# Message layers of a graph network: SyncE fetches the last of every 64 tiles row by row, GpSimd gathers the other 63

## The edit

The loops over iterations on SyncE, GpSimd and VectorE now take two iterations (64 tiles) a turn. GpSimd leaves out the last tile of the second one. SyncE loads the 128 source indices of that tile as one row (`row_idx`), reads them 16 at a time into registers, and issues one transfer of one row of `q_table` (256 bytes) for each into `rows_x`, in groups of 48, 48 and 32 between the loads of indices and edge features. VectorE adds seven tiles from `rows` and the eighth from `rows_x`. The functions `load_blocks` and `held` are as before.

```diff
--- before.py
+++ after.py
@@ -53,6 +53,10 @@
 KE = 3 * DE + 3
 WR = 64
 N_WE = 9
+RG = 16
+ROW_GROUPS = (48, 48, 32, 0)
+PAIRS = ITERS // 2
+ROWS_2 = 16 * (2 * H - 1)
 
 
 class Chain:
@@ -81,7 +85,7 @@
     return value if isinstance(value, int) else engine.snap(value)
 
 
-def build(nc, x, src_cols, dst_cols, dst_flat, dst_first, dst_last, edge_t, attn_l, attn_r,
+def build(nc, x, src_cols, src_rows, dst_cols, dst_flat, dst_first, dst_last, edge_t, attn_l, attn_r,
           w_ij, w_e, w_u, b_u, masks, out):
     ds = bass.ds
     ctx = ExitStack()
@@ -115,6 +119,8 @@
         relc = sb("relc", [PART, 2, K])
         idx = sb("idx", [PART, 2, K], I32)
         edge_f = sb("edge_f", [WR, 2, K, PART], BF16)
+        row_idx = sb("row_idx", [1, PART], I32)
+        rows_x = sb("rows_x", [PART, D])
         block_row = sb("block_row", [1, TILES + K], I32)
         hot_t = sb("hot_t", [PART, 2, 2, 2 * PART], BF16)
         iota_i = sb("iota_i", [PART, 2 * PART], I32)
@@ -287,6 +293,8 @@
 
         s_rows = [[sem(f"s_rows_{b}{h}") for h in range(2)] for b in range(2)]
         s_edge = [sem(f"s_edge{b}") for b in range(2)]
+        s_rowi = sem("s_rowi")
+        s_rowx = sem("s_rowx")
         s_relc = sem("s_relc")
         s_hot = sem("s_hot")
         s_t = sem("s_t")
@@ -412,22 +420,62 @@
                 sp.wait_ge(s_p3, n * PH + (PH + GU))
                 load_weights(n + 1)
 
+            row_regs = [sp.alloc_register(f"row{k}") for k in range(RG)]
+
             def edge(layer):
-                def load(i, first):
-                    g = held(sp, layer * ITERS + i)
-                    for b in range(2):
-                        if not first:
-                            for h in range(2):
-
-                                sp.wait_ge(s_rows[b][h], g * (16 * H))
-                        sp.dma_start(idx[:, b, :], src_cols[:, ds((i * 2 + b) * K, K)]).then_inc(s_idx[b], 16)
-                        if not first:
-
-                            sp.wait_ge(s_pre, g * 16 + (8 * b - 8))
-                        cols = ds((i * 2 + b) * (K * PART), K * PART)
-                        sp.dma_start(edge_f[0:3 * DE, b, :, :].rearrange("p t e -> p (t e)"), e_parts[:, cols]
-                                     ).then_inc(s_edge[b], 16)
-                iterations(sp, ITERS, load)
+                for u in range(GU):
+                    sp.wait_ge(s_qt[u], layer * (16 * GI) + 16 * (GI + 1))
+                hold_waits(sp, s_past[4])
+
+                def load(i, g, gp, odd, first, b):
+                    if not first:
+                        sp.wait_ge(s_rows[b][0], g * (16 * H))
+                        hold_waits(sp, s_past[4])
+                        if b == 0:
+                            sp.wait_ge(s_rows[b][1], g * (16 * H))
+                        elif odd:
+                            sp.wait_ge(s_rows[b][1], gp * ROWS_2 + 16 * H)
+                        else:
+                            sp.wait_ge(s_rows[b][1], gp * ROWS_2)
+                        hold_waits(sp, s_past[4])
+                    sp.dma_start(idx[:, b, :], src_cols[:, ds((i * 2 + b) * K, K)]).then_inc(s_idx[b], 16)
+                    if not first:
+                        sp.wait_ge(s_pre, g * 16 + (8 * b - 8))
+                        hold_waits(sp, s_past[4])
+                    cols = ds((i * 2 + b) * (K * PART), K * PART)
+                    sp.dma_start(edge_f[0:3 * DE, b, :, :].rearrange("p t e -> p (t e)"), e_parts[:, cols]
+                                 ).then_inc(s_edge[b], 16)
+
+                def some_rows(k0, n):
+                    for k in range(k0, k0 + n, RG):
+                        at = load_rows(sp, row_regs, row_idx, k)
+                        for j in range(RG):
+                            sp.dma_start(rows_x[k + j:k + j + 1, :], q_table[ds(at[j], 1), :]).then_inc(s_rowx, 16)
+
+                def body(j, first, last):
+                    gp = held(sp, layer * PAIRS + j)
+                    i, g = held(sp, j * 2), held(sp, gp * 2)
+                    load(i, g, gp, False, first, 1)
+                    sp.dma_start(row_idx[:, :], src_rows[:, ds(j * PART, PART)]).then_inc(s_rowi, 16)
+                    if not first:
+                        sp.wait_ge(s_add, g * 4)
+                        hold_waits(sp, s_past[4])
+                    sp.wait_ge(s_rowi, gp * 16 + 16)
+                    hold_waits(sp, s_past[4])
+                    i1, g1 = held(sp, i + 1), held(sp, g + 1)
+                    nxt = ((i1, g1, True, 0), (i1, g1, True, 1), (held(sp, i + 2), held(sp, g + 2), False, 0), None)
+                    k = 0
+                    for n, step in zip(ROW_GROUPS, nxt):
+                        some_rows(k, n)
+                        k += n
+                        if step is not None and not (last and not step[2]):
+                            load(step[0], step[1], gp, step[2], False, step[3])
+
+                load(0, held(sp, layer * ITERS), None, False, True, 0)
+                body(0, True, False)
+                with sp.Fori(1, PAIRS - 1) as j:
+                    body(j, False, False)
+                body(PAIRS - 1, False, True)
 
             phases(sp, node, edge)
 
@@ -495,8 +543,7 @@
                     pool.wait_ge(s_qt[u], layer * (16 * GI) + 16 * (GI + 1))
                 hold_waits(pool, s_past[0])
 
-                def gathers(i, first):
-                    g = held(pool, layer * ITERS + i)
+                def gathers(g, odd, first):
                     for b in range(2):
                         for h in range(2):
                             if h == 0:
@@ -506,8 +553,13 @@
                                 pool.wait_ge(s_add, held(pool, g * 4 + (2 * b + h - 3)))
                             if h == 0 or not first:
                                 hold_waits(pool, s_past[0])
-                            gather(rows, q_table, b, h * H, h * H + H, s_rows[b][h])
-                iterations(pool, ITERS, gathers)
+                            gather(rows, q_table, b, h * H, h * H + H - odd * b * h, s_rows[b][h])
+
+                def pair(j, first):
+                    g = held(pool, layer * ITERS + j * 2)
+                    gathers(g, 0, first)
+                    gathers(held(pool, g + 1), 1, False)
+                iterations(pool, PAIRS, pair)
 
             phases(pool, node, edge)
 
@@ -1293,7 +1345,7 @@
                     v.tensor_tensor(msg[:, q % 2, 2, :, :], m, msg[:, q % 2, 1, :, :], ALU.subtract
                                     ).then_inc(s_lo[q % 4], 1)
 
-                def halves(i, first):
+                def halves(i, gp, odd, first):
                     g = held(dve, layer * ITERS + i)
                     g32, g16, g4 = held(dve, g * 32), held(dve, g * 16), held(dve, g * 4)
                     r2 = held(dve, layer * (2 * ITERS + 1) + i * 2)
@@ -1314,9 +1366,17 @@
                                 accumulate(g32, q - 2, old, t, t + 1, start=first and q == 2)
                             prepare(q + 1, nxt, t, t + 1)
                         dve.wait_ge(s_pre, g16 + 4 * (q + 1))
-                        dve.wait_ge(s_rows[b][h], g * 128 + 128)
-                        v.tensor_tensor(pre_bank(q), rows[:, b, h * H:h * H + H, :], pre_bank(q), ALU.add
-                                        ).then_inc(s_add, 1)
+                        if q < 3:
+                            dve.wait_ge(s_rows[b][h], g * 128 + 128)
+                        else:
+                            dve.wait_ge(s_rows[b][h], gp * ROWS_2 + (ROWS_2 if odd else 16 * H))
+                        n = H - 1 if q == 3 and odd else H
+                        add = v.tensor_tensor(pre_bank(q)[:, 0:n, :], rows[:, b, h * H:h * H + n, :],
+                                              pre_bank(q)[:, 0:n, :], ALU.add)
+                        if n < H:
+                            dve.wait_ge(s_rowx, gp * (16 * PART) + 16 * PART)
+                            add = v.tensor_tensor(pre_bank(q)[:, n, :], rows_x[:, :], pre_bank(q)[:, n, :], ALU.add)
+                        add.then_inc(s_add, 1)
 
 
                 for u in range(GU):
@@ -1326,7 +1386,12 @@
                 nxt = load_blocks(dve, regs[:H], block_row, 0, H)
                 take(0, held(dve, layer * (2 * ITERS + 1)), 0)
                 prepare(0, nxt, 0, H)
-                iterations(dve, ITERS, halves)
+                def pair(j, first):
+                    gp = held(dve, layer * PAIRS + j)
+                    i = held(dve, j * 2)
+                    halves(i, gp, False, first)
+                    halves(held(dve, i + 1), gp, True, False)
+                iterations(dve, PAIRS, pair)
                 g4 = held(dve, layer * (4 * ITERS) + 4 * ITERS)
                 g32 = held(dve, layer * TILES + TILES)
                 rest(g4, -1)
@@ -1349,6 +1414,12 @@
 
 
     engine.sem_inc(past, 1)
+
+
+def load_rows(engine, regs, row_idx, at):
+
+    engine.load(regs, row_idx[0:1, at:at + RG])
```

(2 more changed lines are left out.)

## The computation

```python
def reference(x, src, dst, edge_attr_16, attn_l, attn_r, msg_w, msg_b, upd_w, upd_b):
    # N = 12500 nodes of 64 features, E = 212500 edges sorted by dst
    # 1: attention over edges (this is the first stage, not touched by the change)
    e = leaky_relu((x @ attn_l)[src] + (x @ attn_r)[dst], 0.2)
    ex = exp(e - segment_max(e, dst)[dst]); a = ex / segment_sum(ex, dst)[dst]
    x = layernorm(x + elu(segment_sum(x[src] * a[:, None], dst)))
    # 2: three message layers
    y = x
    for l in range(3):
        m_in = concatenate([y[dst], y[src], edge_attr_16], axis=1)
        m = relu(m_in @ msg_w[l] + msg_b[l])
        agg = segment_sum(m, dst)
        y = relu(concatenate([y, agg], axis=1) @ upd_w[l] + upd_b[l])
    return layernorm(x + y)
```

## The kernel as it stood

| | |
|---|---|
| time, median of 3 runs | 9010.29 us (9009.61 to 9038.52) |
| the profiled execution | 9015.15 us, span 9013.3 us |
| PE busy | 6906.8 us (77%) |
| POOL busy | 6481.6 us (72%) |
| DVE busy | 6381.2 us (71%) |
| ACT busy | 3131.0 us (35%) |
| mean granted clock of TensorE | 0.65 |
| chain that ended last | PE 34%, POOL 31%, issue 17%, DVE 11% |

### Profiler output for the unedited kernel

How to read it: one execution, slowest core, us unless ns; L and a number is a source line. 1 busy time by engine, 2 the same in 40 slices (tenths; PEclk the granted TensorE clock), 3 DMA queues, 4 the chain that set the end, 5 groups by cost and what they waited for, 6 DMA issues and landing times.

```text
span 9013.3 us, 305648 instructions
## 1 busy us (share of the span) xinstructions
PE 6906.8 (77%) x103650; PEld 5781.3 (64%) x103650; DVE 6381.2 (71%) x24634; ACT 3131.0 (35%) x7461; POOL 6481.6 (72%) x6813
## 2 busy tenths in 40 slices
PE   3545544544588899888888898988888898898887
PEld 2444444444477777777757777777766777777774
DVE  7777777777767666676667666666766666767776
ACT  3444444444233333333333333333333333333333
POOL 5777777777277777777747777777766777777773
PEclk8666666666566656666676656566767656656677
DMA  4222222222111111111111111111111111111111
GB/s 69 42 42 42 41 42 43 43 41 41 40 37 36 36 36 36 36 37 36 36 34 36 37 36 36 36 36 36 37 32 41 36 36 36 36 36 37 36 37 46
DMA packets 423383, 349.00 MB, mean 39 GB/s; under 512 B 243053, under 2 KB 301325, under 8 KB 423055
## 3 DMA queue, kind: packets, MB, share of 16 engines
q0 software_dynamic: 212992, 220.23, 12.5%
q1 hardware_dynamic: 210319, 127.86, 5.5%
HBM read 307.59 MB, written 40.00 MB: 39 GB/s over the span
## 4 chain that ended last, share of the span: by engine, by line
PE 34%; POOL 31%; issue 17%; DVE 11%; ACT 3%; DMA 2%; DVEq 2%; ACTq 0%; POOLq 0%; SPq 0%
POOL rows_raw L455 31%; PE ps L916 12%; PE ps L875 8%; PE ps L912 7%; PE ps L891 4%; ACT hot_t L677 3%; DVE ps L1318 2%; DVE shared L1271 2%; DVE agg_raw L1282 1%; DMA rows_raw<-x_ext,idx 1%; DVE shared L1270 1%; PE ps L827 1%; DVEq L1356 1%; PE ps L813 1%; PE ps L800 1%
## 5 line engine op out<-in xcount | busy, mean ns | idle before, releaser
L455 POOL DMA_INDIRECT rows_raw<-q_table,idx x4992 | 4738.3, 949 | 1549.3 <-issue 1502.7
L1282 DVE TENSOR_TENSOR agg_raw<-agg_raw,ps 128x128 f32 x4992 | 1411.0, 283 | 1484.4 <-PE ps L875 959.8
L916 PE MATMUL ps<-shared,hot_t 128*128 128x64 bf16 x29952 | 2301.2, 228 | 0.0
L912 PE MATMUL ps<-w_e,edge_f 51*128 51x64 bf16 x14976 | 1573.9, 224 | 780.8 <-ACT hot_t L677 773.5
L455 POOL DMA_INDIRECT rows_raw<-x_ext,idx x1664 | 1657.9, 996 | 582.1 <-issue 582.1
L875 PE MATMUL ps<-shared 128*128 128x64 bf16 x29952 | 1891.5, 230 | 18.1 <-DVE agg_raw L1282 17.0
L916 PEld LDWEIGHTS ps<-shared,hot_t 128*128 128x128 bf16 x29952 | 1567.8, 118 | 389.4
L875 PEld LDWEIGHTS ps<-shared 128*128 128x128 bf16 x29952 | 1713.4, 126 | 20.8 <-DVE agg_raw L1282 20.4
L677 ACT COPY hot_t<-ps 128x512 bf16<-128x512 bf16 x2496 | 1398.5, 590 | 853.5 <-PE ps L891 851.9
L912 PEld LDWEIGHTS ps<-w_e,edge_f 51*128 51x128 bf16 x14976 | 848.7, 109 | 1220.4 <-ACT hot_t L677 857.4
L1271 DVE TENSOR_SCALAR shared<-iota,relc 128x256 bf16<-128x256 bf16 x5016 | 1490.3, 297 | 0.0
(11 more groups left out here) (167 smaller groups left out, 4945.4 us busy)
## 6 DMA issues: line engine op xcount, KB each, us to landing
rows_raw<-q_table,idx POOLq DMA_INDIRECT x4992
edge_f<-e_parts SPq DMA_DIRECT2D x312, 192.0 KB
rows_raw<-x_ext,idx POOLq DMA_INDIRECT x1664
e_parts<-x_t_raw SPq DMA_DIRECT2D x104, 192.0 KB, 2.1
x_t_raw<-in_edge_t SPq DMA_DIRECT2D x104, 128.0 KB
q_table<-shared SPq DMA_DIRECT2D x75, 128.0 KB, 2.0
idx<-in_src_cols SPq DMA_DIRECT2D x416, 8.0 KB
x_ext<-xs_t SPq DMA_DIRECT2D x2, 1617.0 KB, 20.1
```

The lines of the kernel that those rows point to most:

```text
L455: nc.gpsimd.indirect_dma_start(dest[:, b, t, :], None, table, IndirectOffsetOnAxis(ap=idx[:, b, t:t + 1], axis=0)).then_inc(s, 16)
L912: nc.tensor.matmul(o, edge_f[0:KE, b, h * H + t, :], w_e3[0:KE, s, :], start=(s == 0), stop=False)
L916: last = nc.tensor.matmul(o, hot_t[:, p % 2, tt, j * PART:(j + 1) * PART], win[:, H * (q % 2) + t, j * PW + s * D:j * PW + (s + 1) * D], s ...
L1282: v.tensor_tensor(a, a, agg_slot(tau)[:, :, 0:D], ALU.add).then_inc(s_acc, 1)
```

## Timing with the edit

Change in run time: +0.23%.

Over 20 runs of each the changed kernel took 9035.74 us (median, 9019.09 to 9055.0), the kernel before 9015.92 us (8998.67 to 9040.76): ratio 1.0023, 95% interval 1.0014 to 1.0031, 20 us slower. The profiled execution after took 9051.12 us and has a span of 9049.3 us, 36 us over that of before; sums over the two traces therefore differ by more than the 20 us between the medians.

The account below looks back on a forecast made before the run. The prediction took GpSimd's gathers and the loop behind them, at almost the same pace, as the bound. It summed 9010 - 48 + 16 - 16 + 8 = 8970, then said 8985 us for a falling clock, range 8935 to 9180 us.

Parts of the forecast that it names:

- A gather at 1.25 us, and a loop behind it at nearly the same pace: GpSimd in the message layers: 0.949 us per gather plus 0.301 us between, almost exactly the pace of the VectorE/TensorE/ScalarE loop.
- At most 48 us of the 97 can come back: 78 fewer GpSimd gathers save 97 us, but little is on the path, so at most about 48 us returns.
- SyncE has room for 128 rows, some 70 us of a pair's 80: SyncE per pair of iterations: 128 more transfers take 56 us, with register loads and waits some 70 of 80 us.
- 5 to 10 us lost: Index load behind 48 rows, some 25 us later; GpSimd cannot run four halves ahead, banking less; 8 us in the sum.
- One turn of VectorE's loop fewer gives 16 us back: VectorE's loop: one turn fewer per pair gives back perhaps as much as the second add costs, 16 us.
- The second add costs about 16 us: VectorE: a second, small add with a wait, about 0.2 us per pair, 16 us in all.
- The granted clock falls as TensorE waits less, 15 us: TensorE's clock: falls when TensorE waits less, moving the forecast from 8970 to 8985 us.
- The rival named in the prediction: SyncE: a row costs 0.55 us or more, a pair 85 us or over, about 9400 us; chance of slower 0.35.

## Review

### Why the prediction was wrong

The main cause: SyncE issues the index loads in program order, behind up to 48 transfers of one row, and GpSimd's gathers paused for 124 us inside the three layers, more than the 97 us that the 78 gathers had cost: 109 us in waits for the late indices, 16 us in short pauses beside them whose releaser the profile does not show. With the index loads moved 32 tiles ahead and nothing else changed, the kernel went from a ratio of 1.0023 to 0.9968, a swing of about 50 us, and pauses of both kinds were gone. With the row transfers alone, all else as before, it took 9061.5 us against 9011.0.

Point by point:

- A gather at 1.25 us, and a loop behind it at nearly the same pace: held. With the row transfers left out, and with them the source term of every 64th tile, the loop became the limit, and GpSimd waited 69.4 us for VectorE's adds in the profiled execution.
- At most 48 us of the 97 can come back: held by the medians. Without the row transfers it was 41 us (ratio 0.9947, 0.9927 to 0.9968, an interval that reaches 66 us), with the index loads ahead 32 us (0.9968).
- SyncE has room for 128 rows, some 70 us of a pair's 80: it had, with less to spare than that. A row cost 0.41 us, near the estimate (0.44), 48 of them with their register loads took 23.3 us, and SyncE waited only about 4.4 us of a pair's 81; the other 77 went to the rows, the loads between them, the register work and a turn of its loop.
- **The step that failed: "5 to 10 us lost" for the late index loads.** The mechanism was named, and the length of one group was near (25 us said, 23.3 us of rows measured); its price was not. It was counted as less room for banking fast stretches. In truth two groups follow one another, so two index loads come 30 and 27 us after the one before them, each more than the 20 us of gathers that a buffer of indices feeds. The first still came in time, the second often did not: 38 times in 78 pairs the gathers stopped outright before the fourth buffer, and with the short pauses beside these stops that made 124 us. Putting 124 for 8 into the sum turns the forecast gain into a loss and gives 9086 us, 50 us above the measured time. Some 25 us of that are explained: before the change the loop behind lagged the gathers by 29 us at the end of the first layer, and after it by 4, so that much of the delay fell into time that was lost anyway. The rest stays open.
- One turn of VectorE's loop fewer gives 16 us back: wrong in kind. The turn became longer, 5.4 us of idle time in place of 1.8, about 245 us more over the layers. But the doubled loop alone, with some 180 us more, gave 8991.0 us against 9011.0 (ratio 0.9981), so it cost nothing at the end. Part of it went into slack: VectorE had waited 960 us for TensorE before and waited 891 us with the doubled loop.
- The second add costs about 16 us: near. It was 0.62 and 0.22 us in place of 0.70, so 0.14 us x 78 = 11 us of VectorE.
- The granted clock falls as TensorE waits less, 15 us: not met. It rose, from 0.65 to 0.68 over the message layers, and TensorE waited more, not less (821 us in place of 774 for ScalarE's copies, 166 in place of 17 for VectorE). No run shows a clock that falls because TensorE waits less. The rise comes with VectorE's doubled loop, which alone gave it too.

The rival named in the prediction, a row at 0.55 us or more with 9400 us in all, did not happen. SyncE was not too slow on the whole; it was late for one small load.

### What to carry to other kernels

An engine with a lot of idle time is not free to take work: everything it issues waits behind that work in program order. Before giving it blocks of transfers, compare the spacing that they force on the small loads between them (here 30 and 27 us) with the time that one such load feeds its consumer (here 20 us), add up over blocks that follow one another, and prefetch that load past the blocks. And when a bound is loosened beside another at the same pace, the second one decides: 97 us off GpSimd were worth 32 to 41 us.

### What the runs showed of the hardware

Doubling the body of a loop made its turn dear. VectorE showed some 261 instructions an iteration in the trace; with two iterations a turn its idle time there rose from 1.8 to 4.7 us and the instruction queue moved 476 packets of 8 KB in place of 33. SyncE's new body, some 452 recorded instructions, added 2.9 us a turn and, with VectorE's loop as before, left 456 packets in place of 33; both together 900. The Trainium skill, page "Runtime: NRT & Kernel Launch", section "Instruction fetch mechanics", says that most engines hold 512 instructions and TensorE 2048, and that a taken branch whose target is not held forces a fetch before execution goes on. The trace agrees with that on VectorE (261 against 522 recorded instructions a turn), and on TensorE, whose body of some 1140 recorded instructions (543 matmuls, as many weight loads and 53 of its sequencer) turned in a kernel whose instruction queue moved 33 packets in all. It does not settle SyncE, whose 452 recorded instructions are fewer than 512 and were fetched again all the same. Such a stall need not cost the kernel time: with VectorE's, here, it was 0.2% faster.

That small gain came with a higher granted clock of TensorE, 0.68 over the message layers against 0.65 (the number before the last two in these rows, the kernel before and then VectorE's doubled loop alone):

```profile
2440.00:8900.00 6460.00, 5654.28 (x85331) 4766.00 (x85332) 4473.97 (x17411) 2098.78 (x3887) 4781.83 (x5081) 0.65 0.16 36
2440.00:8900.00 6460.00, 5482.25 (x85460) 4605.95 (x85458) 4449.98 (x17442) 2093.87 (x3890) 4788.46 (x5086) 0.68 0.18 37
```

It holds over the runs: over the whole execution the clock was 0.672 to 0.685 in ten runs with the doubled loop as the only edit, and 0.642 to 0.668 in 25 of the kernel before. Also, the first layer's last add came 8 us behind the last gather where it had been 29. So the doubled loop raises the clock; that its pause does it, and that the clock is what made the kernel faster, is only argued.
